# Column-half first transposes, a split last tile, and a reordered batch 1 in a macaron layer kernel

## The diff under test

The first two tiles of batch 0 are transposed together, one 128-column half of both at a time into a bank of its own, and the first up products wait for each half by itself; tiles 2 and 3 likewise. The split of the second half of the first weight chunk comes later on ScalarE. The last step makes its product with the low weight part in another bank ahead of the rest, with 24 matmuls of 256 columns in place of 8 of 512 and 8 of 256, and the first of its two additions waits for that bank alone. In the attention, "out" tile 2 of batch 0 moves ahead of the scores of batch 1, "out" tile 3 between them; the transposes of tiles 0 and 1 for the second feed-forward move from behind "loc" 1 of batch 1 to ahead of it. The last mixing of pieces 2 and 3 and their splits each move behind a later up chunk.

```diff
--- before.py
+++ after.py
@@ -96,8 +96,8 @@
                                    (("loc", KD), ("val", KD), ("score", NT), ("pt", NT), ("vw", NT)))
         return ([("qk", 0, 0, 0)] + down[:2] + score[0][:2] + down[2:3] + score[0][2:] + down[3:]
                 + loc[0] + t[1] + val[0] + pt[0][:3] + [("qk", 0, 1, 0)] + loc[1][:1] + pt[0][3:] + vw[0]
-                + out[:2] + score[1][:2] + out[2:3] + score[1][2:] + out[3:] + val[1] + pt[1] + loc[1][1:]
-                + t[0][:2] + vw[1][:1] + t[0][2:3] + vw[1][1:2] + t[0][3:] + vw[1][2:])
+                + out[:3] + score[1][:2] + out[3:] + score[1][2:] + val[1] + pt[1] + t[0][:2] + loc[1][1:]
+                + vw[1][:1] + t[0][2:3] + vw[1][1:2] + t[0][3:] + vw[1][2:])
 
     def second_ffn():
         up, t = [tiles("up", 1, b, NC) for b in range(B)], tiles("t", 2, 1)
@@ -109,7 +109,7 @@
 
 STEPS = steps()
 
-W2S_SPLITS_AFTER = {("up", 0, 0, 7): (0, 1), ("up", 0, 1, 0): (2, 3)}
+W2S_SPLITS_AFTER = {("up", 0, 0, 7): (0, 1), ("up", 0, 1, 1): (2, 3)}
 ATT_SPLITS_AFTER = {("down", 0, 0, 1): (0,), ("down", 0, 0, 2): (1, 2), ("down", 0, 0, 3): (3,),
                     ("up", 0, 1, 4): (4,), ("up", 0, 1, 5): (5,), ("up", 0, 1, 6): (6,)}
 
@@ -132,6 +132,7 @@
 ACCS = numbered({"t", "qk", "had", "down", "score", "pt", "vw", "out"})
 
 SUMS = numbered({"down", "out"})
+LAST = STEPS[-1]
 SOFT = numbered({"pt"})
 
 
@@ -254,7 +255,7 @@
         w13_in = [sem(f"w13_in{c}") for c in range(NC)]
         w2_in, expand_in, proj_in = sem("w2_in"), sem("expand_in"), sem("proj_in")
         const_in, gb_in, pos_in, out_done = sem("const_in"), sem("gb_in"), sem("pos_in"), sem("out_done")
-        ring_full, acc_full = sem("ring_full"), sem("acc_full")
+        ring_full, acc_full, half_full = sem("ring_full"), sem("acc_full"), sem("half_full")
         first_w13_in = [sem("first_w1_in"), sem("first_w3_in")]
         ident_set, ident_ready = sem("ident_set"), sem("ident_ready")
         w13_hi, w13_lo, pool_w13_lo = sem("w13_hi"), sem("w13_lo"), sem("pool_w13_lo")
@@ -312,6 +313,12 @@
 
         def acc_bank(s):
             return acc[:, ACCS[s] % 4]
+
+        def first_normed_T(i, part):
+
+            return XT[:, 0, part, i % 2, (i // 2) * 2 * P:(i // 2 + 1) * 2 * P]
+
+        half_bank = acc[:, (ACCS[LAST] + 1) % 4]
 
         def affine_out(s):
 
@@ -599,6 +606,9 @@
                 else:
                     act.wait_ge(*filled(s))
                     src = acc_bank(s)[:, 0:D]
+                if s[:3] == ("t", 0, 0):
+                    nc.scalar.activation(first_normed_T(i, 0), src, ACT.Copy).then_inc(xt_hi, 1)
+                    return
                 nc.scalar.activation(XT[:, b, 0, :, i * P:(i + 1) * P], src.rearrange("p (k m) -> p k m", k=KD),
                                      ACT.Copy).then_inc(xt_hi, 1)
 
@@ -606,7 +616,6 @@
             act.wait_ge(half_ready, 1)
             nc.scalar.activation(pos[:, 5:6], minus_half[:, 0:1], ACT.Silu).then_inc(table_ready, 1)
             split_first_w13(0)
-            split_first_w13(1)
             pending = None
             for s in STEPS:
                 kind, f, b, i = s
@@ -620,6 +629,7 @@
                         act.wait_ge(gb_in, 16)
                     transposed_high(s)
                     if s == ("t", 0, 0, 1):
+                        split_first_w13(1)
                         split_w13(1)
                     if s == ("t", 0, 0, NT - 1):
                         split_w13(2)
@@ -732,7 +742,7 @@
                 n = NORMED[s]
                 if n >= NT:
                     before = next(r for r in NORMED if NORMED[r] == n - NT)
-                    dve.wait_ge(*filled(before))
+                    dve.wait_ge(*filled(("t", 0, 0, s[3] | 1) if n < 2 * NT else before))
 
             def tile_statistics(kind, s):
 
@@ -816,6 +826,10 @@
                 else:
                     source = acc_bank(s)[:, 0:D]
                 dve.wait_ge(xt_hi, n + 1)
+                if s[:3] == ("t", 0, 0):
+                    nc.vector.tensor_tensor(first_normed_T(i, 1), source, first_normed_T(i, 0).bitcast(F32),
+                                            ALU.subtract).then_inc(xt_lo, 1)
+                    return
                 c = slice(i * P, (i + 1) * P)
                 nc.vector.tensor_tensor(XT[:, b, 1, :, c], source.rearrange("p (k m) -> p k m", k=KD),
                                         XT[:, b, 0, :, c].bitcast(F32), ALU.subtract).then_inc(xt_lo, 1)
@@ -854,11 +868,17 @@
             def add_product(s):
 
                 kind, _, b, t = s
-                dve.wait_ge(*filled(s))
+                if s == LAST:
+                    dve.wait_ge(half_full, 1)
+                    half = half_bank[:, 0:D]
+                else:
+                    dve.wait_ge(*filled(s))
+                    half = acc_bank(s)[:, D:2 * D]
                 if kind == "out":
                     dve.wait_ge(outer_added, NT * b + t + 1)
-                nc.vector.tensor_tensor(X[:, b, t], X[:, b, t], acc_bank(s)[:, D:2 * D], ALU.add).then_inc(x_half, 1)
+                nc.vector.tensor_tensor(X[:, b, t], X[:, b, t], half, ALU.add).then_inc(x_half, 1)
                 dve.wait_ge(x_half, SUMS[s] + 1)
+                dve.wait_ge(*filled(s))
                 nc.vector.tensor_tensor(X[:, b, t], X[:, b, t], acc_bank(s)[:, 0:D], ALU.add).then_inc(x_done, 1)
 
             for pair in range(NT // 2):
@@ -918,9 +938,10 @@
                         last_mixing(m)
                     for m in (0, 1):
                         split_w2s(m)
+                if s == ("up", 0, 1, 0):
                     for m in (2, 3):
                         last_mixing(m)
-                if s == ("up", 0, 1, 0):
+                if s == ("up", 0, 1, 1):
                     for m in (2, 3):
                         split_w2s(m)
                 if s == ("had", 0, 0, 3):
@@ -976,6 +997,11 @@
                 mm(out, stationary(0), moving(1), False, False)
                 return mm(out, stationary(1), moving(0), False, stop)
 
+            def two(out, stationary, moving, start, stop):
+
+                mm(out, stationary(0), moving, start, False)
+                return mm(out, stationary(1), moving, False, stop)
+
             def wide(out, stationary, moving, start, stop):
 
                 mm(out, stationary(0), moving.rearrange("p h d -> p (h d)"), start, False)
@@ -994,8 +1020,6 @@
 
             def transposes(s):
 
-                if s == ("t", 0, 0, 0):
-                    pe.wait_ge(ident_ready, 1)
                 if s in (("t", 0, 1, 2), ("t", 0, 1, 3)):
                     pe.wait_ge(gate_lo, GATES[("up", 0, 0, PSUM_PRODUCTS - 4 + s[3])] + 1)
                 pe.wait_ge(normed_ready, NORMED[s] + 1)
@@ -1004,10 +1028,22 @@
                     ins = nc.tensor.transpose(acc_bank(s)[:, c], normed[:, s[3], c], ident)
                 ins.then_inc(acc_full, 1)
 
+            def first_transposes(pair):
+
+                for i in (2 * pair, 2 * pair + 1):
+                    pe.wait_ge(normed_ready, NORMED[("t", 0, 0, i)] + 1)
+                for k in range(KD):
+                    for m in range(2):
+                        ins = nc.tensor.transpose(acc_bank(("t", 0, 0, 2 * pair + k))[:, m * P:(m + 1) * P],
+                                                  normed[:, 2 * pair + m, k * P:(k + 1) * P], ident)
+                    ins.then_inc(acc_full, 1)
+
             def up_columns(s, w, q):
 
                 _, _, b, i = s
                 for k in range(KD):
+                    if (b, w) == (0, 0) and q != slice(0, S):
+                        pe.wait_ge(xt_lo, (2 if q.start else 0) + k + 1)
                     c = slice((w * KD + k) * P, (w * KD + k + 1) * P)
                     ins = three(ring_bank(s, w)[:, q], lambda h: W13[:, i, h, c], lambda h: XT[:, b, h, k, q],
                                 k == 0, k == KD - 1)
@@ -1017,17 +1053,14 @@
 
                 first, second = ("up", 0, 0, 0), ("up", 0, 0, 1)
                 early, late = slice(0, S // 2), slice(S // 2, S)
-                pe.wait_ge(xt_lo, 2)
                 for w in range(2):
                     pe.wait_ge(w13_lo, w + 1)
                     up_columns(first, w, early)
-                for t in (2, 3):
-                    transposes(("t", 0, 0, t))
+                first_transposes(1)
                 pe.wait_ge(*w13_split(1))
                 pe.wait_ge(warm_done, 2)
                 for w in range(2):
                     up_columns(second, w, early)
-                pe.wait_ge(xt_lo, NT)
                 for s in (first, second):
                     for w in range(2):
                         up_columns(s, w, late).then_inc(ring_full, 1)
@@ -1037,10 +1070,12 @@
             for s in STEPS:
                 kind, f, b, i = s
                 bank_free(s)
-                if kind == "t" and s not in (("t", 0, 0, 2), ("t", 0, 0, 3)):
+                if kind == "t" and s[:3] != ("t", 0, 0):
                     transposes(s)
```

(17 more changed lines are left out.)

## The computation

```python
def ffn(x, W1, W2, W3):
    hidden = silu(x @ W1.T) * (x @ W3.T)      # 1024 wide
    return fwht(hidden) @ W2.T                # Walsh-Hadamard over the hidden axis, scaled by 1/sqrt(1024)

def attention(x, gamma, beta, expand, project, pos_mult):   # x is (2, 512, 256)
    h = layernorm(x) * gamma + beta
    query, key, linear, pre = split(h @ expand.T)           # 32, 32, 512, 512 columns
    geglu = linear * gelu(pre)
    local, value = geglu[..., :256], geglu[..., 256:]
    p = softmax(query @ key.T / sqrt(32) + causal_mask_with_softplus(pos_mult) * (k - q))
    return x + concat(local, p @ value) @ project.T

x = x + 0.5 * ffn(layernorm(x), W1, W2, W3)
x = attention(x, ...)
x = x + 0.5 * ffn(layernorm(x), W1, W2, W3)
```

## Where the time went without the edit

| | before |
|---|---|
| time, median of 3 (range) | 202.59 us (202.47 to 202.61) |
| time of the profiled execution | 202.58 us |
| span of its profile | 200.9 us |
| mean granted TensorE clock | 0.998 |
| PE busy | 194.3 us (97%) |
| DVE busy | 136.5 us (68%) |
| ACT busy | 96.4 us (48%) |
| POOL busy | 50.0 us (25%) |
| chain of work that ended last | PE 77%, DVE 11%, POOL 6%, DMA 2%, ACT 2%, issue 1% |

### One profiled run, no edit

The page is one execution under the profiler, slowest core; times in us unless marked ns, Lnnn a source line. Parts: engine busy times, 40 slices in busy tenths (PEclk is TensorE's granted clock), DMA queues, the critical chain, the costliest instruction groups (busy, mean ns, idle before and its releaser), DMA issues.

```text
span 200.9 us, 2880 instructions
## 1 busy us (share of the span) xinstructions
PE 194.3 (97%) x989; PEld 160.8 (80%) x989; DVE 136.5 (68%) x321; ACT 96.4 (48%) x189; POOL 50.0 (25%) x57
## 2 busy tenths in 40 slices
PE   7899999999999999999999999999999999999993
PEld 2598888788888888888877887888888888888882
DVE  3749777977869967899689897583763532355531
ACT  2377554769417762668763757312553101443200
POOL 4269695000469910397000200001000000000000
PEclk9999999999999999999999999999999999999999
DMA  5990000090000020000200000000000011000011
GB/s 161 364 302 24 0 2 0 0 340 4 0 0 0 3 52 0 0 3 3 52 0 0 3 2 0 0 3 2 0 0 0 3 52 52 0 0 3 0 52 52
DMA packets 4798, 7.72 MB, mean 38 GB/s; under 512 B 816, under 2 KB 3248, under 8 KB 4528
## 3 DMA queue, kind: packets, MB, share of 16 engines
q1 hardware_dynamic: 4352, 7.15, 10.8%
q10 hardware_dynamic: 432, 0.39, 0.6%
HBM read 5.97 MB, written 1.05 MB: 35 GB/s over the span
## 4 chain that ended last, share of the span: by engine, by line
PE 77%; DVE 11%; POOL 6%; DMA 2%; ACT 2%; issue 1%; SPq 0%; DVEq 0%
PE ring L971 44%; PE acc L971 31%; POOL w_raw L484 2%; DMA raw<-w_in 2%; POOL w_raw L482 2%; PE acc L1004 2%; DVE residual L862 1%; DVE normed L727 1%; DVE w_raw L683 1%; DVE residual L860 1%; DVE hidden_T L796 1%; DVE gated L790 1%; DVE bn L742 1%; DVE raw L842 1%; DVE probs_T L902 1%
## 5 line engine op out<-in xcount | busy, mean ns | idle before, releaser
L971 PE MATMUL ring<-normed_T,w_split 128*128 128x512 f32 (+1 forms) x408 | 90.6, 379 | 0.9 <-DVE normed_T L820 0.6
L971 PEld LDWEIGHTS ring<-normed_T,w_split 128*128 128x128 f32 x408 | 72.6, 188 | 15.5 <-DVE normed_T L820 1.1
L554 ACT ACTIVATE gated<-ring 128x512 f32<-128x512 f32 x40 | 23.8, 598 | 52.7 <-PE ring L971 51.3
L971 PE MATMUL acc<-w_split,hidden_T 128*128 128x512 f32 x240 | 44.9, 340 | 0.0
L790 DVE TENSOR_TENSOR gated<-gated,ring 128x512 f32<-128x512 f32 x34 | 23.2, 686 | 27.7 <-PE ring L971 27.4
L971 PEld LDWEIGHTS acc<-w_split,hidden_T 128*128 128x128 f32 x240 | 37.1, 188 | 6.0 <-DVE w_split L896 0.4
L796 DVE TENSOR_TENSOR hidden_T<-gated,hidden_T 128x512 fp32r<-128x512 f32 x32 | 22.7, 709 | 2.2 <-ACT hidden_T L561 1.8
L561 ACT ACTIVATE hidden_T<-gated 128x512 fp32r<-128x512 f32 x32 | 20.1, 628 | 6.2 <-DVE gated L790 5.7
L971 PE MATMUL ring<-normed_T,expand_split 128*128 128x512 f32 x96 | 22.9, 393 | 0.0
L860 DVE TENSOR_TENSOR residual<-residual,acc 128x256 f32<-128x256 f32 x24 | 10.0, 415 | 17.2 <-PE acc L971 17.2
L971 PEld LDWEIGHTS ring<-normed_T,expand_split 128*128 128x128 f32 x96 | 17.7, 188 | 3.7
(11 more groups left out here) (86 smaller groups left out, 187.8 us busy)
## 6 DMA issues: line engine op xcount, KB each, us to landing
raw<-w_in SPq DMA_DIRECT2D x7, 256.0 KB, 4.9
w_raw<-expand_in SPq DMA_DIRECT2D x1, 1152.0 KB, 5.2
w_raw<-w_in SPq DMA_DIRECT2D x1, 1024.0 KB, 7.4
out<-residual SPq DMA_DIRECT2D x8, 128.0 KB, 1.7
residual<-x_in SPq DMA_DIRECT2D x6, 128.0 KB, 6.7
w_raw<-proj_in SPq DMA_DIRECT2D x1, 512.0 KB, 6.1
normed<-normed SPq DMA_DIRECT2D x4, 128.0 KB, 2.2
residual<-x_in ACTq DMA_DIRECT2D x2, 128.0 KB, 2.8
```

The source lines that it names most:

```text
L554: nc.scalar.activation(gated[:, n % GATE_BUFS], ring_bank(s), ACT.Silu if s[0] == "up" else ACT.Gelu).then_inc(act_ready, 1)
L971: return nc.tensor.matmul(out, stationary, moving, start=start, stop=stop)
```

## Expected

The prediction took TensorE, busy for 97% of the span, to bound the kernel. Its terms, 2.5 - 0.5 - 0.3 - 0.8 - 0.2 = +0.7 us, gave 203.3 us, range 202.0 to 204.8.

## Timing with the edit

Slower: a run takes 0.74% more time than it did.

| | before | after |
|---|---|---|
| time, median of 10 runs each (range) | 202.56 us (202.37 to 202.87) | 204.50 us (203.19 to 206.42) |
| time of the profiled execution | 202.58 us | 206.42 us |
| span of its profile | 200.9 us | 204.7 us |
| mean granted TensorE clock in it | 0.998 | 0.983 |
| DVE / ACT / POOL busy | 136.5 / 96.4 / 50.0 us | 136.8 / 96.0 / 49.9 us |

The ratio of after to before is 1.0074, with a 95% interval of 1.0058 to 1.0091 (the slowest run of after, 206.42 us, is left out of it): slower by 0.7%. The two medians in the table lie 1.94 us apart. The ten times of after fall into groups by the mean granted clock of the run: 203.19, 203.34, 203.47 and 203.67 us at 1.0; 204.45, 204.54, 204.54, 204.88 and 205.10 us at 0.992; 206.42 us at 0.983.

What follows compares the result with a forecast made beforehand.

Steps and rivals of the forecast that it cites:

- The wait on the probability tiles: Second feed-forward's first two transposes wait for VectorE's low parts: about 2.9 us new idle, 2.5 us net loss.
- The strongest way to end faster: VectorE, not waiting for reciprocal roots, delivers both low parts by 117.5, halving the stall: about 201.9 us; faster overall 0.23.
- The first transposes: At the start, halving by columns lets the first product begin after one low part: 0.5 us gain.
- The later mixing: With mixing later, the gate product before the first product no longer holds up the ring: 0.3 us gain.
- The scores behind a third output tile: In the attention, score tiles find their rows ready, so batch 1 value products begin 0.8 us sooner.
- The tail: At the end, one 0.42 us addition moves under the matmuls, narrow matmuls cost 0.2 us more: net gain 0.2 us.

## Review

### Why the prediction was right, and what it left out

The measured outcome, 202.56 to 204.50 us, has one main cause: the first two transposes of the second feed-forward were moved to directly behind the probability transposes, whose banks they reuse, so TensorE stands idle for VectorE's low parts of probability tiles 0 and 1 (waits of 2.23 and 0.24 us in the trace, where before the local product ran). With that move undone alone, the kernel took 201.79 us; with that move alone, made in the kernel before, it took 204.35 us; the kernel before took 202.76 us beside both. In six of ten runs a lower clock was added to the wait. The prediction named this cause and its direction and gave 203.3 us with a range of 202.0 to 204.8 us. It left out the clock, which put the median 1.2 us above its figure; that this still lies in the range is owed to the range's width and not to a reason in the sum.

- **The wait on the probability tiles: right.** It was forecast that VectorE delivers tile 1 between 118.4 and 119.4 us and that about 2.9 us of idle come. The delivery released TensorE at 118.86, and the two waits sum to 2.47 us. VectorE was neither later nor sooner than before (its low parts started at 117.59 and 118.39 in both traces). It reached this part 0.27 us sooner and saved a wait of 0.55 us for the reciprocal roots; but with the output sum ahead of the last scores the exponentials ended later on ScalarE, and VectorE then waited 0.81 us for ScalarE's gate. The strongest way to end faster, that VectorE would deliver by 117.5, did not happen.
- **The clock: the step that failed.** The sum priced the idle time as idle time only. In the trace of the slowest run the granted clock was 0.97 over the stretch with the 2.23 us of idle and 0.50, the 1.2 GHz level, over the next 6.5 us, so that twelve matmuls took 5.47 us instead of 3.02. The Trainium skill, page "TensorE: Matmul & The Clock Gate", Part 1, says that the throttled state is the default and that activity releases it; the trace agrees, with 0.50 after the idle stretch and 0.99 again from 124.47 on. It did not happen in every run: four of ten kept a clock of 1.0 and took 203.4 us on average, which is the forecast 203.3; the median lies 1.1 us higher. With the wait filled by ten matmuls of zeros, the clock was 0.999 or above in six of seven runs and the median 203.42 us; the seventh run, at 0.661, is not explained.
- **The first transposes: mis-sized.** The forecast was 0.5 us for starting the first product after one low part. The wait itself shrank nearly so, from 0.61 to 0.16 us, but the first product started only 0.16 us sooner (7.97 to 7.81), and 0.1 us sooner in the changed kernel with the whole order of the attention put back (201.59 us). A pair transposed by column halves needs both tiles normalized, so the transposes began at 6.38 instead of 6.03, and the wait in front of them grew from 0.4 to 0.8 us.
- **The later mixing: direction right, too small.** Forecast 0.3 us. The 48 matmuls up to the mixed weight took 11.60 us before, 11.18 us after (28.90 to 40.08), and 11.02 us with the order of the attention put back: 0.4 to 0.6 us.
- **The scores behind a third output tile: right in place, no gain by itself.** Forecast was that the values of batch 1 begin 0.8 us sooner. They began 1.02 us sooner (109.00), of which 0.28 us came from ahead of the reordered steps. Without the moved transposes this brought nothing: with them put back alone TensorE reached the first up product of the second feed-forward at 123.50, with the whole order of the attention put back at 123.38, since VectorE sets the pace there. In the forecast the 0.8 us stood on both sides, as a gain and as an earlier arrival at the wait, so this miss did not change the sum.
- **The tail: mis-sized.** Forecast 0.2 us, measured 3.70 - 3.36 = 0.34 us.

Put together from the runs on one chip, where the kernel before took 202.76 us: start, mixing and tail alone, the order of the attention put back, 201.59 - 202.76 = -1.17 us; the new order of output and score tiles with them 201.79 - 201.59 = +0.20 us; the moved transposes at a full clock, taken from the kernel with the filled wait, 203.42 - 201.79 = +1.63 us. The second of these is not clear of noise. That is +0.66 us, beside +0.86 us of the four runs at a full clock in the comparison of the two kernels (203.42 against 202.56). The clock adds 1.1 us to the median. So the forecast of +0.7 us was the sum at a full clock; that it came so close is partly luck, as a start too good and a mixing and tail too small cancelled.

### What to carry to other kernels

Before a step is moved forward, look up which buffer it reuses and who still reads it: here the bank's last reader was on VectorE, which was busy for 3.44 of the 3.48 us up to the release, and the step that was pushed back had been the cover for that. Where TensorE then stands still, price the idle time and also the half clock that can follow it, and expect a spread from run to run; independent work in the gap, even useless matmuls, avoided the second part in six of seven runs here. An earlier arrival of TensorE is worth nothing where the next release comes from another engine that is no sooner.

### What the runs showed of the hardware

In the one trace that has the fall, TensorE ran nothing but small transposes between its products, ten of them from 114.45 us and four more from 117.93 us, with idle stretches of 2.23 and 0.24 us, until the next product began at 119.20. The granted clock was 1.00 up to 117.50 us and 0.74 from there to 117.93, so it fell within the long idle stretch; it was 0.50 through the twelve matmuls of the local product, to 124.47, and rose to 0.94 and 1.00 behind them. Six of ten runs of this kernel had a mean clock of 0.992 or 0.983, four had 1.0. With idle stretches of 1.18 and 0.50 us at the same place, the profiled run kept 1.00 over them, and one run of four had 0.992; of the kernel before, which has no such stretch, it was one of 26. That so short a stretch can cost the clock, and does so in some runs only, was not expected. What decides it between runs of one kernel is not shown by these runs, nor whether the idle time alone or the transposes around it too have a part in it.
